# Cross attention with mixture-of-experts: fused relu and bound, normalisations on ScalarE, reordered copies, two buffers for expert halves

**Profile.** The page is one execution under the profiler, slowest core; times in us unless marked ns, Lnnn a source line. Parts: engine busy times, 40 slices in busy tenths (PEclk is TensorE's granted clock), DMA queues, the critical chain, the costliest instruction groups (busy, mean ns, idle before and its releaser), DMA issues. The chain is left out here.

```text
span 1875.6 us, 38477 instructions
## 1 busy us (share of the span) xinstructions
PE 1630.2 (87%) x11844; PEld 1350.0 (72%) x11845; DVE 1137.8 (61%) x1798; ACT 685.2 (37%) x1084; POOL 712.5 (38%) x892
## 2 busy tenths in 40 slices
PE   5888998989999974679948999999999999979992
PEld 4666776767777753669837888888888888868881
DVE  4777777777677763999713444444444444437775
ACT  4556666665666653111102222222222222221210
POOL 1444433443344333089212222222222222217776
PEclk9999999999999987789969999999999999999996
DMA  4465555455555555412235455655555556539987
GB/s 176 163 214 198 207 204 195 171 186 201 182 173 209 178 187 192 170 46 79 69 106 179 176 174 179 213 202 179 178 175 174 179 180 221 190 110 326 313 260 221
DMA packets 104906, 343.84 MB, mean 183 GB/s; under 512 B 12928, under 2 KB 14976, under 8 KB 99456
## 3 DMA queue, kind: packets, MB, share of 16 engines
q1 hardware_dynamic: 77600, 211.87, 31.9%
q0 software_dynamic: 27232, 131.09, 21.0%
HBM read 610.30 MB, written 132.12 MB: 396 GB/s over the span
## 5 line engine op out<-in xcount | busy, mean ns | idle before, releaser
L63 PE MATMUL up_ps<-expert_weights,rows_t 128*128 x1728 | 435.2, 401 | 10.6 <-issue 10.6
L63 PEld LDWEIGHTS up_ps<-expert_weights,rows_t 128*128 128x128 f32 x1728 | 316.6, 190 | 72.0 <-issue 11.0
L746 DVE TENSOR_TENSOR probs<-probs,bound 128x1024 f32<-128x1024 f32 x128 | 186.4, 1497 | 93.6 <-ACT probs L560 93.6
L1390 POOL DMA_INDIRECT rows<-xn_rows,token_of_place x144 | 145.9, 1013 | 222.9 <-PE rows_ps L1426 195.5
L1542 DVE TENSOR_TENSOR hidden<-up_ps,silu_g 128x256 f32<-128x256 f32 x144 | 61.2, 425 | 275.8 <-ACT silu_g L1512 275.8
L63 PE MATMUL down_ps<-expert_weights,hidden_t 128*128 x864 | 219.9, 390 | 1.0 <-DVE hidden_t L1546 1.0
L63 PEld LDWEIGHTS down_ps<-expert_weights,hidden_t 128*128 128x128 f32 x864 | 162.1, 188 | 34.8 <-issue 1.3
L1627 POOL DMA_INDIRECT picked_rows<-sorted_y,place_of x128 | 147.4, 1151 | 71.7 <-issue 38.7
L1512 ACT ACTIVATE silu_g<-up_ps 128x256 f32<-128x256 f32 x144 | 55.4, 385 | 324.4 <-PE up_ps L63 324.4
L301 POOL TENSOR_TENSOR expert_part_low<-expert_part,expert_part_high 128x1536 fp32r<-128x1536 f32 x36 | 142.2, 3949 | 71.4 <-ACT expert_part_high L599 71.4
L1502 ACT CAST rows_t<-rows_ps 128x512 fp32r<-128x512 f32 x144 | 84.5, 587 | 227.6 <-PE rows_ps L1426 227.6
(11 more groups left out here) (193 smaller groups left out, 2688.3 us busy)
## 6 DMA issues: line engine op xcount, KB each, us to landing
expert_weights<-weights_high POOLq DMA_DIRECT2D x144, 1536.0 KB
expert_weights<-weights_low POOLq DMA_DIRECT2D x144, 1536.0 KB
sorted_y<-result SPq DMA_DIRECT2D x144, 256.0 KB, 2.0
expert_part<-in_w_experts SPq DMA_DIRECT2D x36, 768.0 KB, 6.5
weights_high<-expert_part_high SPq DMA_DIRECT2D x36, 768.0 KB, 3.3
weights_low<-expert_part_low SPq DMA_DIRECT2D x36, 768.0 KB, 4.0
ctx_in<-in_ctx_t SPq DMA_DIRECT2D x16, 512.0 KB, 4.0
x_in<-in_x SPq DMA_DIRECT2D x16, 512.0 KB, 6.2
```

Of the source, the lines that this page charges most:

```text
L63: instruction = nc.tensor.matmul(out, left, right, start=(first and n == 0 and k == 0), stop=(last and n == len(pairs) - 1 and k == 2))
L746: nc.vector.tensor_tensor(x, x, bound[:, st:st + 1, :].to_broadcast([P, 4, S]), ALU.min).then_inc(masked, 1)
L1390: pool.indirect_dma_start(rows[:, b % 4, :], None, xn2_rows, bass.IndirectOffsetOnAxis(ap=plan["token"][:, b:b + 1], axis=0), bounds_check ...
```

**Timings so far.**

| what | before |
|---|---|
| time, median of 3 runs | 1871.2 us (1869.38 to 1873.55) |
| the profiled execution: time, span | 1877.24 us, 1875.6 us |
| busy: PE, DVE, ACT, POOL | 1630.2, 1137.8, 685.2, 712.5 us |
| 400 to 440 us of the span: PE, DVE, ACT, POOL busy | 36.03, 29.26, 26.22, 15.58 us of 40 |
| 720 to 760 us: the same | 12.81, 16.55, 6.56, 8.85 us of 40 |
| L746 bound, L560 relu, L567 square, x128 each | 186.4, 135.7, 133.9 us |
| L753 reciprocal, 160 to 640 us, x47 | 82.4 us, 1753 ns each |

**Computes.**

```python
def sparse_norm(scores, nbias):
    t = relu(scores + nbias[0])
    t = t * t
    return t / (t.sum(-1, keepdims=True) + 1e-32)

rq = (layernorm(x) @ Wq.T).reshape(b, q, H, 32)
kv = (ctx @ Wkv.T).reshape(b, s, 2, H, 32)
scores = einsum('bqhd,bshd->bhqs', rq, rk) / sqrt(32)
scores = where(mask, -1e32, scores)
o = einsum('bhqs,bshd->bqhd', sparse_norm(scores, nbias), rv)
x = x + o @ Wo.T
x = x + ffn(layernorm(x), ...)        # routed experts and a shared expert
```

**Change tried.**

- Relu and the masking bound become one VectorE instruction. It reads the scores from PSUM, takes the maximum with minus nbias and the minimum with the bound less nbias; the square on ScalarE adds nbias. The scale is applied to the queries as they are copied. TensorE may write the next scores when `masked` has been signalled, where it waited for `positive` before.
- Both normalisations (two instructions each) and the making of the bound go from VectorE to ScalarE; GpSimd makes the shift, minus mean times rstd, with two more instructions each time.
- The order changes: both `tokens_low` ahead of the second bound on VectorE, the transposed output and the second normalisation earlier on ScalarE, the copy of the first expert half later; on GpSimd the second normalisation's rstd ahead of the expert half.
- Loaded expert halves have two buffers, and each is loaded one half further ahead.
- The stage's semaphores are released in a later stage.

```diff
-            def relu(i, c):
-
-                at_least(act, av_ready, 4 * i + c - 1)
-                at_least(act, scores_ready, 4 * i + c + 1)
-                for st in range(ST):
-                    nc.scalar.activation(probs[:, c % 2, st, :, :], sc[:, :, st, :], ACT.Relu,
-                                         bias=nbias[:, 0:1], scale=scale).then_inc(positive, 1)
-
             def square(i, c):
                 for st in range(ST):
                     at_least(act, masked, 8 * i + 2 * c + st + 1)
                     x = probs[:, c % 2, st, :, :].rearrange("p h s -> p (h s)")
-                    nc.scalar.activation(x, x, ACT.Square).then_inc(probs_ready, 1)
+                    nc.scalar.activation(x, x, ACT.Square, bias=nbias[:, 0:1]).then_inc(probs_ready, 1)
...
             def apply_mask(i, c):
-                at_least(dve, bound_ready, ST * (i + 1))
+                at_least(dve, bound_ready, i + 1)
+                at_least(dve, av_ready, 4 * i + c - 1)
+                at_least(dve, scores_ready, 4 * i + c + 1)
                 for st in range(ST):
-                    at_least(dve, positive, 8 * i + 2 * c + st + 1)
-                    x = probs[:, c % 2, st, :, :]
-                    nc.vector.tensor_tensor(x, x, bound[:, st:st + 1, :].to_broadcast([P, 4, S]), ALU.min).then_inc(masked, 1)
+                    nc.vector.scalar_tensor_tensor(out=probs[:, c % 2, st, :, :], in0=sc[:, :, st, :],
+                                                   scalar=minus_nbias[:, 0:1],
+                                                   in1=bound[:, st:st + 1, :].to_broadcast([P, 4, S]), op0=ALU.max,
+                                                   op1=ALU.min).then_inc(masked, 1)
...
             def scores(i, c):
...
-                at_least(pe, positive, 8 * i + 2 * c)
+                at_least(pe, masked, 8 * i + 2 * c)
...
+            def normalise(dst, src, which, n, shift_done, done):
+                at_least(act, shift_done, n + 1)
+                for t in range(ST):
+                    nc.scalar.activation(dst[:, t, :], src[:, t, :], ACT.Identity, bias=shift[:, which, t:t + 1],
+                                         scale=rstd[:, which, t:t + 1]).then_inc(done, 1)
+            def make_bound(i):
+
+                at_least(act, mask_loaded, 16 * (i + 1))
+                at_least(act, masked, 8 * i)
+                nc.scalar.activation(bound[:], mask[:], ACT.Identity, bias=biggest[:, 0:1], scale=-big).then_inc(open_ready, 1)
+                at_least(act, open_ready, i + 1)
+                nc.scalar.activation(bound[:], bound[:], ACT.Identity, bias=minus_nbias[:, 0:1]).then_inc(bound_ready, 1)
...
             # ScalarE
-            def body(i, back=True, more=True):
+            def body(i, back=True, more=True, more2=True):
                 j, n = i - 1, i + 1
-                relu(i, 0)
                 if more:
                     context_high(n)
                 square(i, 0)
-                expert_high(nth_half(i))
                 if more:
                     tokens_high(n, 0)
-                relu(i, 1)
-                if more:
                     tokens_high(n, 1)
                 square(i, 1)
+                if back:
+                    normalise2(j)
                 if more:
                     keys_high(n, 0)
                     queries_high(n, 0)
-                output_high(i, 0)
-                relu(i, 2)
                 if back:
                     xn2t_out(j, 0)
                     xn2t_out(j, 1)
+                output_high(i, 0)
+                expert_high(nth_half(i), turn_of(i, 0), loads_of(i, 0))
                 square(i, 2)
                 output_high(i, 1)
                 if back:
                     gate_parts_out(j)
-                relu(i, 3)
-                expert_high(nth_half(i) + 1)
                 square(i, 3)
+                expert_high(nth_half(i) + 1, turn_of(i, 1), loads_of(i, 1))
                 if more:
                     queries_high(n, 1)
...
                 if more:
                     keys_high(n, 1)
+                    if more2:
+                        normalise1(n + 1)
+                    make_bound(n)
                     v_out(n, 0)
...
             # VectorE
                 if more:
                     tokens_low(n, 0)
+                    tokens_low(n, 1)
                 apply_mask(i, 1)
                 if more:
-                    tokens_low(n, 1)
                     keys_low(n, 0)
-                if back:
-                    normalise2(j)
                 divide(i, 0)
                 if more:
                     queries_low(n, 0)
                 if more2:
                     moments1(n + 1)
                 apply_mask(i, 2)
                 divide(i, 1)
-                if more2:
-                    normalise1(n + 1)
                 apply_mask(i, 3)
                 divide(i, 2)
                 if more:
                     queries_low(n, 1)
                     keys_low(n, 1)
-                    make_bound(n)
                 divide(i, 3)
...
-        part = sb("expert_part", [P, HALF])
+        part = sb("expert_part", [P, 2, HALF])
```

More of the change, by code:

```diff
@@ L77, in stage_attend @@
     HALF = W // 2
-    assert JOBS == HEADS + SHARED_PARTS
+    assert JOBS == HEADS + SHARED_PARTS and B == HEADS
     scale = float(HEAD_DIM) ** -0.5
+    big = float(np.finfo(np.float32).max)
+    held = []
     with ExitStack() as ctx:
@@ L85, in sem @@
         def sem(name):
-            return ctx.enter_context(nc.semaphore(name))
+            held.append(nc.alloc_semaphore(name))
+            return held[-1]
         wk, wq, wv, wo = (sb(n, [P, 2, C, D], F32R) for n in ("wk", "wq", "wv", "wo"))
@@ L96, in stage_attend @@
         nbias = sb("nbias_all", [P, 1])
+        minus_nbias = sb("minus_nbias", [P, 1])
         x_in = sb("x_in", [P, ST, D])
@@ L106, in stage_attend @@
         rstd = sb("rstd", [P, 2, ST])
+        shift = sb("shift", [P, 2, ST])
+        minus_mean = sb("minus_mean", [P, 2, ST])
+        zeros = sb("zeros", [P, ST])
+        biggest = sb("biggest", [P, 1])
         spacer = sb("spacer", [P, 2])
@@ L132, in stage_attend @@
         consts_loaded = sem("consts_loaded")
-        x_loaded, ctx_loaded, mask_loaded, res_loaded, part_loaded = (
-            sem(n) for n in ("x_loaded", "ctx_loaded", "mask_loaded", "res_loaded", "part_loaded"))
+        x_loaded, ctx_loaded, mask_loaded, res_loaded = (
+            sem(n) for n in ("x_loaded", "ctx_loaded", "mask_loaded", "res_loaded"))
+        part_loaded = [sem(f"part_loaded{n}") for n in range(2)]
         xn2_kept, base_stored, xn2t_stored, part_stored = (
@@ L155, in stage_attend @@
             sem(n) for n in ("q_ready", "k_ready", "masked", "den_ready", "rec_ready", "o_ready"))
-        eps1, rstd1, eps2, rstd2, ctx_low, o_low, part_low_ready = (
-            sem(n) for n in ("eps1", "rstd1", "eps2", "rstd2", "ctx_low", "o_low",
+        eps1, rstd1, shift1, eps2, rstd2, shift2, ctx_low, o_low, part_low_ready = (
+            sem(n) for n in ("eps1", "rstd1", "shift1", "eps2", "rstd2", "shift2", "ctx_low", "o_low",
                              "part_low_ready"))
@@ L181, in nth_half, with turn_of, loads_of @@
             return 2 * i + 2 + (min(i - (B - 2), 2) if isinstance(i, int) and i >= B - 2 else 0)
+        def turn_of(i, n):
+            return ((nth_half(i) if isinstance(i, int) else 0) + n) % 2
+        def loads_of(i, n):
+            return (nth_half(i) + n) // 2 + 1 if isinstance(i, int) else i + 2
         def pick(ap, i, *more):
@@ L197, in load, with load_part @@
                 sp.dma_start(dst, src).then_inc(loaded, 16)
-            def load_part(e, h, nth):
-                load(part[:], pick(parts, e, h), part_low_ready, nth, part_loaded)
+            def load_part(e, h, turn, nth):
+                load(part[:, turn, :], pick(parts, e, h), part_low_ready, nth - 1, part_loaded[turn])
             def store_part(e, h, nth):
@@ L233, in _ @@
             load(x_res[:], pick(tokens, 0), x1_ready, 0, res_loaded)
-            load_part(0, 0, 0)
+            load_part(0, 0, 0, 0)
+            load_part(0, 1, 1, 1)
             def body(i, back=True, ahead2=True, more=True):
+                count = len(halves(i))
                 split = [(*half, nth_half(i) + n) for n, half in enumerate(halves(i))]
+                after = halves(i + 1)[0:2] if not isinstance(i, int) or i + 1 < HEADS else []
+                ahead = [(*half, (nth_half(i) if isinstance(i, int) else 0) + n, nth_half(i) + n)
+                         for n, half in enumerate(halves(i) + after)][2:]
+                ahead = [(e, h, turn % 2, nth) for e, h, turn, nth in ahead] + [None] * (2 - len(after))
                 if ahead2:
@@ L241, in body @@
                 store_part(*split[0])
-                load_part(*split[1])
+                if ahead[0]:
+                    load_part(*ahead[0])
                 if back:
@@ L245, in body @@
                 else:
```

(103 more changed lines are left out.)

5 lines of the change are left out of this document (2 added, 3 removed).

**After the run.** Change in run time: -1.7%.

The changed kernel takes 1841.4 us (median of 4 runs, 1839.58 to 1844.62) against 1870.29 us (4 runs), so it is 28.9 us faster by the medians, or 1.5%. The recorded ratio, 0.9831 with a 95% interval of 0.9813 to 0.9849, puts the gain at 1.5 to 1.9%: small, but clear of the noise. The profiled execution after took 1844.62 us, with a span of 1843.0 us; before it was 1877.24 and 1875.6. The batches are steps 0 to 15 of the stage.

The account below looks back on a forecast made before the run. The prediction took TensorE to bound the attention stage. From 1871 us it subtracted 16 for steady steps, 10 for the last step and 3 for the first two steps and stage's end: 1842 us, range 1826 to 1857.

Parts of the forecast that it names:

- All three steady waits of TensorE shrink.: Steady steps: TensorE's waits for division result, transposed second normalisation and tokens' low half, together 3.8 us a step, all shrink.
- A new wait of about 2 us arises: Steady step: VectorE's chain releases the fourth scores about 0.6 us later, a new wait of about 2 us.
- 1.1 us net in each of 14 steps, 16 us.: Steady steps: net gain of about 1.1 us in each of 14, together 16 us, after the new wait.
- Without relu the last step loses 10 us.: Last step, with no projections to hide behind: without the relu behind ScalarE's expert half, 10 us less.
- The first two steps and the stage's end give 3 us.: First two steps and end of the attention stage: perhaps 3 us less.
- The way to a slower kernel: a fused pass of 2 us.: VectorE's chain: fused pass takes 2 us instead of 1.2, each pair grows 1.6 us; about 1890 us, chance of slower 0.04.
- The normalisations off VectorE as a part of the gain.: Steady steps: taking the normalisations off VectorE was among the changes expected to shrink the three waits; no separate size.

**Why the prediction was right, and where it was not.**

The stage has sixteen steps, 0 to 15, one for each batch. The main cause of the measured 28.9 us is the fused pass, which takes relu off ScalarE and out of the chain between scores and squares, together with the later places of the expert copies on ScalarE. Neither is enough. Everything but the fusion left the kernel at 1872.22 us against 1871.88; the fusion by itself made it 1926.39 us. The fusion with only the second expert copy moved behind the fourth square made it 1854.76 us against 1872.57, 17.8 us of the gain. What is left comes in the first steps and the last, and there each half of the change does a part of it:

| us | before | fusion, second copy later | all but the fusion | the full change |
|---|---|---|---|---|
| steps 0 to 2 | 137.93 | 135.28 | 132.65 | 125.07 |
| last step, to its output projection | 45.26 | 41.48 | 40.61 | 34.09 |

It isn't the normalisations on ScalarE or the second buffer: without the first these stretches took 120.57 and 34.47 us, and with one buffer 124.41 and 34.30. The order remains. The trace of the kernel with the fusion and the second copy later points at the first expert copy, which there waits 7.13 us for its load in an early step with the tokens' copies behind it, and 6.94 us in the last step with the second square behind it; this copy was not moved by itself, so that part is argued from the trace.

Point by point:

- *All three steady waits of TensorE shrink.* Right. The waits for the transposed output (1.49 us) and for the tokens' low half (0.55 us) vanished. So did the wait for a division before the last attention product (1.73 us), while that before the second one grew from 0.20 to 0.76 us.
- *A new wait of about 2 us arises, as score banks are now released by VectorE and not by relu, and the fourth scores start 0.6 us later in the step.* Right: 2.11 us, and 0.4 us later. With the moments taken out of VectorE's chain ahead of the third bound, the wait fell to 0.6 us and the kernel to 1820.03 us. So this wait took back more than half of the 3.8 us that the vanished waits had cost.
- *1.1 us net in each of 14 steps, 16 us.* The steps at full granted clock gained more, 41.74 - 40.38 = 1.36 us, but four of the twelve steps 3 to 14 took 41.9 us at a granted clock of 0.96. In the kernel before a step at 0.96 took 41.74 us like the others, since its lost time ran into the 1.7 us wait. Steps 3 to 14 gained 11.6 us together. A wait that is removed was also a cushion; the prediction counted it as pure loss.
- *Without relu the last step loses 10 us.* The size is right, 11.2 us, and the reason is half of it. With relu gone and the first expert copy at its old place the step lost 3.8 us; that copy, which the prediction saw waiting for its load with relu behind it, then had the second square behind it. The rest, 7.4 us, came only with the new order, to which the prediction gave no part of this term.
- *The first two steps and the stage's end give 3 us.* The sum is near, its terms are not. The first normalisation on ScalarE stands ahead of the copy of the second weight and costs most of 5.3 us before the first scores (3.8 us came back with the normalisations on VectorE), which the prediction did not see. Steps 0 to 2 gain 12.9 us. In two of them a third expert half is copied; before, that copy stood ahead of the first relu, one bound pair took 6.93 us beside GpSimd's passes, and the two steps took 47.8 us each, against 42 after. The stage's end gains 1.8 us. The prediction had priced these long steps at most like steady ones, and its fourteen steady steps, first two and last make seventeen steps of sixteen, one step at 1.1 us too many. These misses cancel for the most part.
- *The way to a slower kernel: a fused pass of 2 us.* It took 1.28 us. The real danger was another one, and the prediction did not name it: with the relu gone, ScalarE's copy of the second expert half releases GpSimd just as VectorE normalises, and that pair of passes took 4.18 us instead of 1.00. The change avoids it twice, as the copy stands behind the fourth square and the normalisation is on ScalarE. The later copy is enough: with it, and the normalisations back on VectorE, the kernel took 1836.04 us. The other alone was not run.
- *The normalisations off VectorE as a part of the gain.* The chain in the prediction had them on ScalarE ahead of the keys' copy, which is where they are; moving them brought nothing (40.76 us a step, and 40.74 with them back on VectorE). They stand in the same chain on either engine, 1.5 us on ScalarE and 1.0 us on VectorE. The second buffer, which the prediction gave no price, brought nothing either (1841.88 us with one buffer).

So the predicted 1842 us met the measured 1841.4 closer than its terms did, and that is luck. The mechanism was right in the steady steps; in the last step the size was right and half of the reason; the start was missed; and the clock took back about 6 us (four steps at 1.5 us) of a steady gain that I had set too small.

**What to carry to other kernels.**

When a pass is removed from an engine that works in order, look at what stood behind it: that work now starts sooner and may release a third engine onto something critical. Here one such copy made the difference between a gain of 18 us and a loss of 54. And when a buffer's release moves from one engine to another, follow the new releaser's whole chain; one call of 1.5 us moved out of it was worth 21 us more.

**What the runs showed of the hardware.**

A long GpSimd pass over SBUF blocks some VectorE passes and leaves others alone. The groups by instruction, with shortest, median and longest ns: the bound before (two tensors from SBUF), the normalisation in the kernel with the fusion alone (one tensor from SBUF), and the fused pass after (one tensor from PSUM, one from SBUF).

```profile
L746 DVE TENSOR_TENSOR probs<-probs,bound x128: 1190/1218/3621, 42.7 to 713.0; 128x1024 f32<-128x1024 f32 x128
```

```profile
L680 DVE TENSOR_SCALAR xn<-x_in,mean_var,rstd x32: 533/544/3740, 13.9 to 680.8; 128x512 f32<-128x512 f32 x32
```

```profile
L769 DVE SCALAR_TENSOR_TENSOR probs<-attend_scores,minus_nbias,bound x128: 1252/1276/1286, 49.5 to 680.5; 128x1024 f32<-128x1024 f32 x128
```

The first two stretch to over 3.6 us, about the length of the GpSimd pass (3.5 us); the third never does, in 128 instructions, though 36 of them ran in part or in whole beside a GpSimd pass over an expert half. So the fusion has a second benefit that no count of passes shows: the bound lost its collisions, 1497 ns on average before and 1277 after, and GpSimd's pass went from 3949 to 3485 ns. The new order alone does a part of this: with all of the change but the fusion the bound took 1316 ns and GpSimd's pass 3627. The Trainium skill, page "SBUF — State Buffer", section "SBUF: two separate sides", says that VectorE and GpSimd share a port pair as an exclusive lock, which the instruction that starts first holds to its end while the other fully blocks, and that on VectorE's side it concerns instructions in a 2-port mode or, against a GpSimd instruction that reads SBUF, with two SBUF inputs. These three rows agree with it: the bound has two SBUF inputs, the fused pass has one, and the normalisation of 3740 ns waited out a whole GpSimd pass that had begun some 0.04 us earlier. With its one SBUF input the normalisation falls under the rule only if it ran in a 2-port mode, which the trace does not tell.
